# Bias products and layer-1 products moved into the last accumulation stage, with a longer warm-up

### Which function is being tuned?

```python
out1 = white_features @ w_in.T + b_in            # (512, 256)
out2 = black_features @ w_in.T + b_in            # (512, 256)
x = clip(concatenate([out1, out2], axis=1), 0, 1)  # (512, 512)
x = clip(x @ w_h1.T + b_h1, 0, 1)                # (512, 32)
x = clip(x @ w_h2.T + b_h2, 0, 1)                # (512, 32)
return x @ w_out.T + b_out                       # (512, 1)
```

### Which lines change?

The warm-up gets 26 matmuls instead of 18. The three bias products go from the start to the point behind the first of the four accumulators of the last stage, and the load of their rows goes from ScalarE's queue to the SyncE queue behind the feature loads of the start. The layer-1 products of an accumulator are issued one accumulator later, instead of all behind the last one.

```diff
-WARM_UP_MATMULS = 18
+WARM_UP_MATMULS = 26
...
+            sp.dma_start(rows[:, :], bias_rows).then_inc(rows_loaded, 16)
             sp.dma_start(par[:, :], params).then_inc(params_loaded, 16)
...
-            act.dma_start(rows[:, :], bias_rows).then_inc(rows_loaded, 16)
...
             for _ in range(WARM_UP_MATMULS):
                 pe.matmul(warm[:, 0:P], ones_block, ones_block, start=True, stop=True)
 
-            pe.wait_ge(rows_loaded, 16)
-            pe.matmul(h1_acc[:, 0:P], rows[:, 0:P], ones_row, start=True, stop=False, skip_group_check=True)
-            pe.matmul(h2_acc[:, 0:P], rows[:, P:2 * P], ones_row, start=True, stop=False)
-            pe.matmul(y_acc[0:quarters, 0:P], rows[:, 2 * P:2 * P + quarters], ones_row, start=True, stop=False)
...
             for b in range(4):
+                if b == 1:
+
+                    pe.wait_ge(rows_loaded, 16)
+                    pe.wait_ge(params_loaded, 16)
+                    pe.matmul(h1_acc[:, 0:P], rows[:, 0:P], ones_row, start=True, stop=False, skip_group_check=True)
+                    pe.matmul(h2_acc[:, 0:P], rows[:, P:2 * P], ones_row, start=True, stop=False)
+                    pe.matmul(y_acc[0:quarters, 0:P], rows[:, 2 * P:2 * P + quarters], ones_row, start=True, stop=False)
                 tiles = [((chunks - LAST_CHUNKS) * TC + n) for n in range(LAST_CHUNKS * TC)]
                 for n in tiles:
                     for w_part, x_part in ((hi, hi), (hi, lo), (lo, hi)):
                         last = product(b, w_part, x_part, n // TC % SLOTS, n % TC,
                                        stop=(n == tiles[-1] and w_part is lo))
                 last.then_inc(x_summed, 1)
-
-            pe.wait_ge(params_loaded, 16)
-            for b in range(3):
-                h1_products(b)
+                if b >= 1:
+                    h1_products(b - 1)
             h1_products(3).then_inc(h1_summed, 1)
```

### Where does the old version spend its time?

The page is one execution under the profiler, slowest core; times in us unless marked ns, Lnnn a source line. Parts: engine busy times, 40 slices in busy tenths (PEclk is TensorE's granted clock), DMA queues, the critical chain, the costliest instruction groups (busy, mean ns, idle before and its releaser), DMA issues.

```text
span 121.5 us, 1501 instructions
## 1 busy us (share of the span) xinstructions
PE 117.9 (97%) x542; PEld 96.1 (79%) x542; DVE 62.3 (51%) x57; ACT 54.2 (45%) x54; POOL 0.2 (0%) x4
## 2 busy tenths in 40 slices
PE   7999999999999999999999999999999999999982
PEld 6768888888888888888888888888888888888840
DVE  0429599099999365472918355371917450011121
ACT  4248684487773708163461807254361800022220
POOL 0000000000000000000000000000000000000000
PEclk9999999999999999999999999999999999999999
DMA  3999999999999999684756839490000000000000
GB/s 101 201 345 424 418 416 431 425 421 432 408 408 401 391 394 357 175 361 121 324 172 260 287 155 347 128 378 0 0 0 0 0 0 0 0 0 5 0 0 3
DMA packets 4333, 26.39 MB, mean 217 GB/s; under 512 B 485, under 2 KB 746, under 8 KB 2282
## 3 DMA queue, kind: packets, MB, share of 16 engines
q1 hardware_dynamic: 4328, 26.35, 56.9%
q10 hardware_dynamic: 2, 0.00, 0.0%
HBM read 26.35 MB, written 0.00 MB: 217 GB/s over the span
## 4 chain that ended last, share of the span: by engine, by line
PE 96%; DVE 1%; ACT 0%; issue 0%
PE x_acc L247 92%; PE warm L272 2%; PE h_acc L317 1%; PE h_acc L275 1%; PE y_acc L277 0%; PE h_acc L337 0%; ACT x_relu L193 0%; PE h_acc L276 0%; PE y_acc L339 0%; DVE x_act L233 0%; DVE h_act L237 0%; DVE h_act L235 0%; DVE y L239 0%
## 5 line engine op out<-in xcount | busy, mean ns | idle before, releaser
L199 DVE TENSOR_TENSOR lo<-raw,hi 128x1280 fp32r<-128x1280 f32 (+3 forms) x45 | 58.8, 1341 | 36.2 <-ACT hi L164 35.7
L164 ACT ACTIVATE hi<-raw 128x1280 fp32r<-128x1280 f32 (+3 forms) x45 | 49.5, 1143 | 44.9 <-PE x_acc L247 32.7
L247 PE MATMUL x_acc<-lo,hi 128*128 128x512 f32 x160 | 51.5, 395 | 0.0
L247 PE MATMUL x_acc<-hi 128*128 128x512 f32 (+1 forms) x162 | 46.4, 395 | 0.0
L247 PE MATMUL x_acc<-hi,lo 128*128 128x512 f32 x160 | 46.0, 395 | 0.0
L247 PEld LDWEIGHTS x_acc<-hi 128*128 128x128 f32 x162 | 31.1, 194 | 7.2 <-ACT hi L164 0.5
L247 PEld LDWEIGHTS x_acc<-lo,hi 128*128 128x128 f32 x160 | 30.6, 191 | 6.5
L247 PEld LDWEIGHTS x_acc<-hi,lo 128*128 128x128 f32 x160 | 30.5, 191 | 6.2
L193 ACT ACTIVATE x_relu<-x_acc,par 128x256 f32<-128x256 f32 x8 | 3.4, 471 | 16.7 <-PE x_acc L247 16.7
L233 DVE TENSOR_SCALAR x_act<-x_relu 128x256 f32<-128x256 f32 x8 | 2.4, 294 | 16.2 <-ACT x_relu L193 16.0
L272 PE MATMUL warm<-const-bfloat16-1.0 128*128 128x128 bf16 x18 | 2.1, 311 | 0.8 <-PEq L371 0.8
(11 more groups left out here) (11 smaller groups left out, 2.6 us busy)
## 6 DMA issues: line engine op xcount, KB each, us to landing
raw<-features SPq DMA_DIRECT2D x16, 1280.0 KB, 7.6
raw<-features SPq DMA_DIRECT2D x4, 640.0 KB, 9.5
raw<-features SPq DMA_DIRECT2D x5, 256.0 KB, 6.2
raw<-features SPq DMA_DIRECT2D x3, 384.0 KB, 6.7
par<-params SPq DMA_DIRECT2D x1, 131.0 KB, 10.7
raw<-features SPq DMA_DIRECT2D x1, 128.0 KB, 2.6
rows<-bias_rows ACTq DMA_DIRECT2D x1, 1.0 KB
out<-y SPq DMA_DIRECT2D x1, 2.0 KB
```

Source lines behind the costliest of these rows:

```text
L164: act.activation(hi[s][:, t, cols], raw[s][:, t, cols], ACT.Copy).then_inc(signal, n)
L199: dve.tensor_tensor(lo[s][:, t, cols], raw[s][:, t, cols], hi[s][:, t, cols].bitcast(F32), ALU.subtract).then_inc(signal, n)
L247: return pe.matmul(x_acc[b][:, cols], w_part[s][:, t, half * P:(half + 1) * P], x_part[s][:, t, x_cols], start=start, stop=stop)
```

### What were the times without the change?

| what | value |
|---|---|
| time, median of 3 runs | 123.26 us (122.87 to 123.28) |
| profiled execution: its time, its span | 123.28 us, 121.5 us |
| TensorE matmul busy | 117.9 us (97% of the span) |
| chain that ended last | PE 96%, DVE 1%, ACT 0% |
| x_acc products (L247) on that chain | 92% of the span |
| warm-up products (L272) | 18 in 2.1 us busy |
| layer-2 product (L337), 128x128 float32, 2 passes | 0.49 us for both |
| granted TensorE clock | 1.0 in the whole span |

### Faster or slower?

The edit cost 1.0% of the run time.

The changed kernel took 124.43 us (124.24 to 125.14) against 123.06 us of the kernel before on the same chip: ratio 1.0101, 95% interval 1.0064 to 1.0139. It is slower.

The account below looks back on a forecast made before the run. The prediction took TensorE to bound the kernel, with x_acc products running almost to the end. It summed 123.26 + 1.1 (moved products) - 0.8 (earlier clock) to about 123.55 us, and predicted 123.5 us, range 122.6 to 124.5 us.

Parts of the forecast that it names:

- likeliest case: Whole kernel: time within 0.5% of before, chance 0.52, against 0.18 for faster and 0.30 for slower.
- Its two mechanisms: Last stage: moved products add about 1.1 us; start: an earlier full clock saves an expected 0.8 us.
- the moved layer-1 products lose their cover: Before the last block: two sets lose their hiding pause, 0.2 us each plus about 0.2 us each for exposed weight loads.
- the bias products cost 0.6 us at the fast clock, plus one exposed load: Last stage: the three bias products coming in cost an estimated 0.6 us plus one exposed load.
- the sum of these: Last stage: moved layer-1 sets and bias products together add about 1.1 us.
- the earlier clock saves 0.8 us: Start: eight more warm-up products raise the clock by 7.1 us, saving 0.9 us at seven in ten; 0.8 us expected.
- the half microsecond saved by removing the bias products from the start is lost in the wait for the black features: Start: first products begin near 4.0 us, but the half microsecond is lost waiting for ScalarE's black half.

### Why was the prediction right in its range and wrong in its likeliest case?

The prediction gave 123.5 us, within 0.5% of before as the likeliest case, and a range of 122.6 to 124.5 us. The kernel took 124.43 us, 1.0% slower, just inside the range. That it fell inside was partly luck: compared again with the kernel before, it took 124.87 us, outside the range. Its two mechanisms were there, and both were mis-sized in the same direction: the moved products cost 2.3 us and not 1.1 us, and the new start gave 0.4 us and not 0.8 us.

**The main cause.** The change moves 22 short passes (six of bias products, sixteen of layer-1 products) into the stretch where TensorE never waits, and they break the stream of x_acc products three times. From its first to its last x_acc product the last stage of the accumulation went from 10.66 to 13.00 us. With only the layer-1 products moved, the stage grew by 1.16 us and the kernel from 122.62 to 123.86 us; with the bias products moved, the new start kept and the layer-1 products put back at the end, by the same 1.16 us, and the kernel took 123.73 us. Behind the last x_acc product nothing became shorter, 4.02 us before and after: the layer-1 products had run there in the time in which ScalarE and VectorE prepare the last block, and TensorE now spends more of it idle.

**Step: the moved layer-1 products lose their cover.** Right, but priced too low. Their price was put at 0.2 us of passes and 0.2 us of exposed weight loads for each set of eight passes. The runs gave 0.58 us: about 0.22 us for the passes and 0.36 us for the break. Putting both sets at one break cost 0.84 us instead of 1.16 us with the same work, so the break has a price of its own. It shows in three places: 0.09 us between the last product and the first short pass, some 0.13 us beyond the passes' own time up to the next product, and 0.11 us more than usual from the first product behind it to the second. Around the short passes the weight loads start together with their matmul instead of one product ahead (at 110.05 and 110.40 us with only the layer-1 products moved); that they make up the extra time is argued from their starts, and no run isolates it. The Trainium skill, "TensorE: Matmul & The Clock Gate", section "Architectural detail: the array is 16× 32×32, not 1× 128×128", says that TensorE's queue can pull weight loads ahead of matmuls in flight. The trace of the steady stream agrees, with each load one product ahead (109.51 us for the product of 109.73 us); around the short passes it shows loads that weren't pulled ahead. What keeps them back wasn't settled: no wait stands ahead of the product behind the short passes, a change of accumulator alone doesn't do it, and the kind of product wasn't varied.

**Step: the bias products cost 0.6 us at the fast clock, plus one exposed load.** Too low: 1.16 us, 0.94 us of it from their first pass to the next x_acc product. Each of the three pairs of passes took 0.30 to 0.33 us, not 0.2 us, and the stream pays about 0.2 us more around them for the break. They saved no such time at the start, because there the features set the pace: with the bias products left out and the old 18 warm-up products the kernel took 122.76 us against 122.62 us.

**Step: the sum of these.** The prediction's own terms, twice 0.4 us and 0.6 us, make 1.4 us and not the 1.1 us that it carried on; with 1.4 us its forecast would have been about 123.9 us, at the edge of slower. The measured sum is 2.3 us.

**Step: the earlier clock saves 0.8 us.** The clock did rise earlier. In the trace before, products were 0.43 us apart until about 10 us, the 1.2 GHz level; in four traces with the new start they were about 0.23 us apart from 6 us or sooner, while the granted clock read full in all of them. But the new start alone, with the bias products left out, took 122.26 us against 122.62 us: 0.36 us, not 0.8 us. The failing step was to take one trace's clock for the usual one. That execution, at 123.28 us, was as slow as the slowest of 29 of the kernel before (122.13 to 123.28); two other traces with the old start were fast from 8.2 and 7.6 us. Even in that trace at most 0.7 us was to be had and not 0.9 us, as ScalarE had converted the next tile's first part at about 9.1 us and not at 8.9 us. Once the clock is up by then, TensorE starts the second tile 0.9 us after ScalarE begins to convert it, in seven of the eight traces, and ScalarE waits for features that land between 7.4 and 8.6 us. An earlier clock then only makes TensorE wait: 0.80 and 1.01 us in the trace of the new start alone. The Trainium skill, "TensorE: Matmul & The Clock Gate", section "What's actually happening", says that the point of the rise varies from run to run, as the activity monitor runs free of the kernel. The rises at 10, 8.2 and 7.6 us under the same start agree with that. Where the section gives ±0.5 us for it, these three lie 2.4 us apart, and the measurement decides.

**Step: the half microsecond saved by removing the bias products from the start is lost in the wait for the black features.** Right in its outcome: without them and with the old 18 warm-up products the kernel took 122.76 us against 122.62 us. In the trace of that run it wasn't the black features that took it back: TensorE didn't wait for them, and its weight load waited 0.47 us for the second tile.

In sum, 1.16 + 1.16 - 0.36 = 1.96 us; the two comparisons of the whole change gave 1.4 us (ratio 1.0101, 0.8 to 1.7 us) and 2.2 us (ratio 1.0182, 1.5 to 3.0 us). What the moved products cost is the same in both traces of the changed kernel; what the new start gives back is the uncertain term.

### What carries over to other kernels?

Before filling a gap earlier in the stream, ask whether the work already has one: short products that ran while another engine was waited for cost nothing here, and a dense matmul stream makes them pay their passes and about a third of a microsecond for each break (0.36 us here). If they must go in, put them at one break. Before pricing a late clock from a single trace, see whether its execution time is usual for the kernel, and which transfer sets the pace once the clock is up.

### What did the runs show of the hardware beyond that?

- After a break, x_acc products don't follow each other at the old distance at once. Behind the first layer-1 set of the changed kernel they start at 110.75, 111.09, 111.32, 111.55 and 111.79 us: 0.34 us, then 0.23 to 0.24 us, where the unbroken stream has 0.227 us. Over the rest of the block that adds some 0.04 us.
- The three bias products took 1.67 us at the start (2.85 to 4.52 us, ahead of the rise of the clock) and 0.94 us in the last stage, although each has only one row of weights.
- The same start code reached the fast level at about 7.6, 8.2 and 10 us in three traces, all with a granted clock that read 1.0 there; the distance between products shows it, the clock row does not.
